# Keys and queries of an attention and expert block, split and placed by halves

### What is the reference?

```python
def _L0_ffn_ref(x, ...):                  # D_MODEL 128, 16 heads of 8, 4 experts, 512 hidden
    q = (x @ Wq.T).reshape(b, t, N_HEADS, HEAD_DIM).transpose(0, 2, 1, 3)
    latent = layernorm(x @ Wdkv.T, ln_g, ln_b)
    k = (latent @ Wuk.T).reshape(...).transpose(0, 2, 1, 3)
    v = (latent @ Wuv.T).reshape(...).transpose(0, 2, 1, 3)
    q, k = apply_rope(q), apply_rope(k)
    scores = jnp.einsum('bhqd,bhkd->bhqk', q, k) / np.sqrt(HEAD_DIM)
    scores = jnp.where(causal, scores, -jnp.inf)
    attn = jax.nn.softmax(scores, axis=-1)
    x = x + (attention out) @ Wo.T
    logits = rmsnorm(x, norm2_w) @ gate_w.T + gate_b
    onehot = one_hot(argmax(logits))
    h = relu(einsum('btd,ehd->bteh', x, W1) + b1)
    return x + einsum('btd,bte->btd', einsum('bteh,edh->bted', h, W2) + b2, onehot)

x = x + 0.5 * _L0_ffn_ref(_layernorm(x), ...)
x = x + _L0_attn_ref(_layernorm(x))
x = x + 0.5 * _L0_ffn_ref(_layernorm(x), ...)
```

### Which lines change?

- The leading parts and rests of queries and keys are made by halves of 256 tokens: add, mask and subtraction of one half, then of the other. The add, which stood right behind the rotary products, is part of the split now.
- In item 0 all placements and copies are done by halves too (`PUT_Q0`, `PUT_Q0b`, ...); in item 1 only that of the keys of group 0. A new stream "h" in MERGE holds the second halves.
- The maxima of the first pass wait for first halves only, those of the second pass for the second halves. In the third pass the first group takes its "early" units (256 keys) before its "late" ones (512 keys).
- The turned product of keys and queries is one product with a widened weight instead of two of 64 columns.
- In the expert chain the choice's small operations are interleaved with those of the normed input, and the first hidden product waits for the high mask alone; its low product waits for the low mask.

```diff
@@ -84,7 +84,8 @@
 
 
 MAX_KINDS = (("01",), ("2", "3"), ("late", "early"))
-MAX_UNITS = tuple(tuple((kind, GROUP * g + pair) for g in range(NG) for kind in kinds for pair in range(GROUP)) for kinds in MAX_KINDS)
+MAX_UNITS = tuple(tuple((kind, GROUP * g + pair) for g in range(NG) for kind in (kinds if g or kinds[0] != "late" else kinds[::-1]) for pair in range(GROUP))
+                  for kinds in MAX_KINDS)
 MAX_TILES = {"01": ((0, 0, 0), (1, 0, 128)), "2": ((0, 0, 0),), "3": ((1, 0, 0),),
              "late": ((1, 0, 0),), "early": ((0, 0, 0),)}
 N_MAX = tuple(len(units) for units in MAX_UNITS)
@@ -139,6 +140,9 @@
 MID = (("mid_moments", 1), ("mid_norm", 1), "T_U1", "DOTS1", ("esim", 1), "DOTS2", ("av", 1),
        ("esim", 2), "DOTS3", ("av", 2), ("esim", 3), ("av", 3), ("attend", 0), ("attend", 1))
 FRONT = ("T_X", "moments", "LATENT", "zn", "T_Z", "K", "KTURN", ("split_k", 0))
+
+
+SECOND_HALF = ((("split_k", 1), ("split_q", 1), *(f"PUT_{s}{g}b" for g in range(NG) for s in "QK")), (("split_k", 1), "PUT_K0b"))
 QUERY = (("norm", "T_N", "Q", "QTURN", ("split_q", 0)), ("norm", "T_OWN", "Q", "QTURN", ("split_q", 0)))
 RESIDUAL = (("u",), ("u", "ROWS"))
 CHAIN = ("T_O", "WO", "T_X2", "LOGIT", "FROW", "CHOSEN", "split_x", *(("mask", e) for e in range(NE)))
...
@@ -193,20 +199,20 @@
     return [x if len(x) == 3 and isinstance(x, tuple) else (*x, item) if isinstance(x, tuple) else ("work", x, item) if x[0].isupper() else (x, 0, item) for x in names]
 
 
-STREAMS = "fqurawxmtspoceg"
+STREAMS, BY_ITEM = "fqurawxmtspocegh", "fqurawxgh"
 
 
 MERGE = """
-ff17fq5ff860qffqqqsfggggmmtgg3mmwmtu2mtswggmmmmmmmmtmtpsmm4mwmtstmtmmmpstpttpstspssptpxtxmtsxstsspss
-wcsspcpssspcsppcxcpoccoccpepeeeeeeeeeeeeeeccecceeeeeceeceeceeececcecoeeeeeaoeeeeeeeeceeeeeeeeeeceeee
-eeeeeaeeaeaeffarafarfffarafffffffffffqfqfqqqffgfsgggmmmgmgumgtmmtmsmmtustgmmmptsmtpmsmtsptspsppspppp
-cccccccocoeeceeeeceeeeeeeeceeeeeeeeeeeeeeeeeee
+ff17fq5ff860qffqqqsfgghghgmhmtghg3mmwmtu2mtswggmhmhmmmhmmhmtmthpsmhm4mwmtstmtmmmpstpttpstspssptpxtxm
+tsxstsspsswcsspcpssspcsppcxcpoccoccpepeeeeeeeeeeeeeeccecceeeeeceeceeceeececcecoeeeeeaoeeeeeeeeceeeee
+eeeeeceeeeeeeeeaeeaeaeffarafarfffarafffffffffffqfqfqqqffgfhsghggmmmgmgumgtmmtmsmmtustgmmmptsmtpmsmts
+ptspsppsppppcccccccocoeeceeeeceeeeeeeeceeeeeeeeeeeeeeeeeee
 """
 
 
 def schedule():
 
-    rest = {name: iter([e for item in range(N_ITEM if name in "fqurawxg" else N_PASS) for e in events_of(name, item)]) for name in STREAMS}
+    rest = {name: iter([e for item in range(N_ITEM if name in BY_ITEM else N_PASS) for e in events_of(name, item)]) for name in STREAMS}
     setup = {"1": ("work", "CENTER", 0), "0": ("work", "LATENT_W", 0), "3": ("idle", 0, 0), "4": ("gate", 0, 0), "2": ("work", "OWN", 0),
              "5": ("affine", 0, 0), "6": ("wq", 0, 0), "7": ("place", 0, 0), "8": ("place", 1, 0)}
     out = [setup[x] if x in setup else next(rest[x]) for x in "".join(MERGE.split())]
@@ -295,13 +301,13 @@
             return Signal(sem(name), per)
 
 
-        wq = sb("wq", [P, P])
+        wq = sb("wq", [P, P + P // 2])
         wdkv = sb("wdkv", [P, LAT])
         centering = sb("centering", [P, P])
         wdkv_centered = sb("wdkv_centered", [P, LAT])
         wukv_raw = sb("wukv_raw", [LAT, 2 * P])
         lat_affine = sb("lat_affine", [LAT, P])
-        wk = sb("wk", [P, P])
+        wk = sb("wk", [P, P + P // 2])
         wv = sb("wv", [P, P])
         wo = sb("wo", [P, P])
         gate = sb("gate", [P, NE])
...
@@ -773,11 +785,11 @@
                 act.wait_ge(gather_ready, s + 1)
                 nc.scalar.activation(put_at[s][:, :, :, :].bitcast(F32R), put_raw[s][:, :, :, :], ACT.Copy).then_inc(put_ready[s], 1)
 
-            def round_leading(item, s):
-
-                cols = (QUERIES[item], T)[s]
-                act.wait_ge(*leading_ready[s].at(item, 1))
-                nc.scalar.activation(parts[:, s, 0, 0:cols].bitcast(F32R), rope_b[s][:, 0:cols], ACT.Copy).then_inc(leading_rounded[s].sem, 1)
+            def round_leading(item, s, h):
+
+                cols = slice(T // 2 * h, T // 2 * (h + 1))
+                act.wait_ge(*leading_ready[s].at(item, h + 1))
+                nc.scalar.activation(parts[:, s, 0, cols].bitcast(F32R), rope_b[s][:, cols], ACT.Copy).then_inc(leading_rounded[s].sem, 1)
 
             def residual_input(item):
 
...
@@ -842,16 +854,18 @@
                         act.wait_ge(*filled(item - 1, f"T_OUT{pairs}"))
                     copy(item, k, oT_raw[:, pairs, :], half)
                 elif k.startswith("PUT_"):
-                    s, g = "QK".index(k[4]), int(k[5:])
+                    s, g = "QK".index(k[4]), int(k[5])
+                    cols = slice(0, T) if item and s and g else half_of(k)
                     if s == 0:
-                        copy(item, k, qs[item][:, g, :].bitcast(F32R), half if item else whole)
+                        copy(item, k, qs[item][:, g, cols].bitcast(F32R), half)
                     else:
 
                         i = bank_of(item, k)
                         if item == g == 0:
                             act.wait_ge(tables, 16 * 4)
                         act.wait_ge(*filled(item, k))
-                        nc.scalar.activation(ks[:, g, :].bitcast(F32R), W[i][:, :], ACT.Identity, bias=minus_at[:, 0:1]).then_inc(w_free[i].sem, 1)
+                        nc.scalar.activation(ks[:, g, cols].bitcast(F32R), W[i][:, 0:cols.stop - cols.start], ACT.Identity, bias=minus_at[:, 0:1])\
+                            .then_inc(w_free[i].sem, 1)
                 elif k == "CHOSEN":
                     copy(item, k, chosen[:, :], half)
                 elif k.startswith("T_U"):
@@ -941,17 +955,10 @@
 
                 def emit(bank):
                     pe.matmul(bank[:, 0:cols], high, x_high, start=True, stop=False)
+                    if c % NC == 0:
+                        pe.wait_ge(*mask_ready.at(item, c // NC + 1))
                     pe.matmul(bank[:, 0:cols], high, x_low, start=False, stop=False)
                     return pe.matmul(bank[:, 0:cols], low, x_high, start=False, stop=True)
-                return emit
-
-            def turned_product(weight, rhs):
-
-                def emit(bank):
-                    for half in range(2):
-                        h0, h1 = P // 2 * half, P // 2 * (1 - half)
-                        last = pe.matmul(bank[h1:h1 + P // 2, 0:rhs.shape[1]], weight[:, h0:h0 + P // 2], rhs, start=True, stop=True)
-                    return last
                 return emit
 
             def by_token(src, weight, cols, tiles=NT):
@@ -971,13 +978,11 @@
                     return last
                 return emit
 
-            def put(item, s, g):
-
-                cols = (QUERIES[item], T)[s]
+            def put(s, g, cols):
 
                 def emit(bank):
                     for part in range(SPLIT):
-                        last = pe.matmul(bank[:, 0:cols], put_at[s][:, part, g, :].bitcast(F32R), parts[:, s, part, 0:cols].bitcast(F32R),
+                        last = pe.matmul(bank[:, 0:cols.stop - cols.start], put_at[s][:, part, g, :].bitcast(F32R), parts[:, s, part, cols].bitcast(F32R),
                                          start=(part == 0), stop=(part == SPLIT - 1))
                     return last
                 return emit
@@ -1113,18 +1118,18 @@
                     if item == 0:
                         pe.wait_ge(wq_scaled, 1)
                     pe.wait_ge(*read_out(item, "T_OWN" if item else "T_N"))
-                    return product(wq[:, :], own_nT[:, :] if item else nT[:, :])
+                    return product(wq[:, 0:P], own_nT[:, :] if item else nT[:, :])
                 if name == "T_Z":
                     return turned_as_made(lambda t: zn[:, t, :], [(t, zn_made.at(item, t + 1) if t < NT - 1 else read_out(item, "LATENT")) for t in range(NT)])
                 if name == "K":
                     if item == 0:
                         pe.wait_ge(*read_out(0, "LATENT_W"))
                     pe.wait_ge(*read_out(item, "T_Z"))
-                    return product(wk[:, :], znT[:, :])
+                    return product(wk[:, 0:P], znT[:, :])
                 if name == "QTURN":
-                    return turned_product(wq[:, :], own_nT[:, :] if item else nT[:, :])
+                    return product(wq[:, P // 2:], own_nT[:, :] if item else nT[:, :])
                 if name == "KTURN":
-                    return turned_product(wk[:, :], znT[:, :])
+                    return product(wk[:, P // 2:], znT[:, :])
                 if name == "V":
                     pe.wait_ge(*read_out(item, "T_Z"))
                     if item == 0:
@@ -1169,13 +1174,14 @@
                     pe.wait_ge(*read_out(item, "T_X2"))
                     return by_token(x2T, gate[:, :], NE, TILES)
                 if name.startswith("PUT_"):
-                    s, g = "QK".index(name[4]), int(name[5:])
+                    s, g = "QK".index(name[4]), int(name[5])
```

(112 more changed lines are left out.)

### What does the profiler show before the change?

How to read it: one execution, slowest core, us unless ns; L and a number is a source line. 1 busy time by engine, 2 the same in 40 slices (tenths; PEclk the granted TensorE clock), 3 DMA queues, 4 the chain that set the end, 5 groups by cost and what they waited for, 6 DMA issues and landing times.

```text
span 212.1 us, 3848 instructions; the slowest of 8 cores (208.0 to 212.1 us)
## 1 busy us (share of the span) xinstructions
PE 177.9 (84%) x1360; PEld 117.4 (55%) x1372; DVE 121.0 (57%) x471; ACT 92.0 (43%) x173; POOL 49.5 (23%) x123
## 2 busy tenths in 40 slices
PE   2799899579888888888999997789898879677994
PEld 1544466223343445568989965645444545445994
DVE  4459499898859454352383146365779694345110
ACT  3250734300414789746455626213344636512452
POOL 7690002500203315500201031014000536420000
PEclk9999999956799999999999999979999999999799
DMA  2579200000000000000000000000000000000000
GB/s 60 122 140 297 64 3 2 0 0 3 2 0 0 3 0 5 0 0 3 0 5 0 0 3 0 0 0 0 3 0 2 2 3 0 3 0 0 0 3 25
DMA packets 3770, 3.97 MB, mean 19 GB/s; under 512 B 1572, under 2 KB 3240, under 8 KB 3496
## 3 DMA queue, kind: packets, MB, share of 16 engines
q1 hardware_dynamic: 3752, 3.74, 7.3%
HBM read 3.60 MB, written 0.13 MB: 18 GB/s over the span
## 4 chain that ended last, share of the span: by engine, by line
PE 43%; DVE 29%; issue 12%; ACT 11%; DMA 2%; POOL 1%; SPq 0%; DVEq 0%; ACTq 0%; POOLq 0%
DVE score L1475 11%; PE score L1260 8%; ACT pT L808 6%; PE work L1200 6%; PE work L1065 4%; PE score L1223 2%; PE work L961 2%; PE score L1242 2%; PE score L1200 2%; PE work L943 2%; DVE row_max L1475 2%; DMA wdkv<-in_WdkvT 2%; PE work L945 2%; PE work L944 2%; PE work L929 1%
## 5 line engine op out<-in xcount | busy, mean ns | idle before, releaser
L808 ACT ACTIVATE pT<-score 128x768 f32<-128x768 f32 (+2 forms) x40 | 30.1, 814 | 31.2 <-PE score L1242 31.1
L1475 DVE CUSTOM_DVE_ANT_0 score<-score,mask_q 128x128 f32<-128x128 f32 (+3 forms) x64 | 29.2, 524 | 4.6 <-PE score L1223 4.6
L1260 PE MATMUL score<-w,hid 128*128 128x128 f32 x192 | 31.3, 288 | 0.3 <-ACT hid L901 0.2
L1260 PEld LDWEIGHTS score<-w,hid 128*128 128x128 f32 x192 | 26.0, 196 | 1.3 <-ACT hid L901 1.1
L901 ACT ACTIVATE hid<-work,b 128x256 f32<-128x256 f32 x38 | 18.0, 475 | 18.5 <-PE work L945 18.4
L1200 PE MATMUL work<-mask_q,ident_b 128*128 128x512 bf16 x77 | 24.0, 454 | 0.5 <-issue 0.4
L1223 PE MATMUL score<-ks,qs 32*128 32x256 f32 (+3 forms) x96 | 17.1, 440 | 6.6 <-DVE row_max L1475 4.1
L676 POOL TENSOR_SCALAR_AFFINE_SELECT pT<-pT 128x256 f32<-128x256 f32 x32 | 12.3, 418 | 36.7 <-ACT pT L808 36.7
L1475 DVE CUSTOM_DVE_ANT_0 score<-score,own_mask 128x512 f32<-128x512 f32 (+1 forms) x32 | 16.9, 590 | 4.4 <-PE score L1223 4.3
L1065 PE MATMUL work<-pT,v 128*32 128x256 f32 (+3 forms) x320 | 17.1, 336 | 1.2 <-DVE pT L1502 1.0
L696 POOL TENSOR_TENSOR pT<-pT,own_keep 128x128 int32<-128x128 int32 (+1 forms) x21 | 11.0, 553 | 26.1 <-ACT pT L808 26.1
(11 more groups left out here) (252 smaller groups left out, 301.8 us busy)
## 6 DMA issues: line engine op xcount, KB each, us to landing
hid<-in_W1T SPq DMA_DIRECT2D x1, 1024.0 KB
w<-in_W2T SPq DMA_DIRECT2D x1, 1024.0 KB, 10.9
x_rows<-in_x SPq DMA_DIRECT2D x1, 256.0 KB, 3.0
cos<-in_cos SPq DMA_DIRECT2D x1, 256.0 KB, 4.3
turned_sin<-in_sin SPq DMA_DIRECT2D x2, 128.0 KB, 4.3
own_cos<-in_own_cos SPq DMA_DIRECT2D x1, 128.0 KB, 10.5
own_turned_sin<-in_own_sin SPq DMA_DIRECT2D x2, 64.0 KB, 9.9
pick_own<-in_pick_own SPq DMA_DIRECT2D x1, 128.0 KB, 9.1
```

What stands on the lines that cost most here:

```text
L808: nc.scalar.activation(dst, src, ACT.Exp, scale=SCALE).then_inc(sc_free[i].sem, 1)
L1260: last = pe.matmul(accum_y[:, t * P:(t + 1) * P], hid[:, c % 4, t * P:(t + 1) * P], w2[:, c, :], start=False, stop=(c == NCH - 1 and t == ...
L1475: ins = V_.tensor_tensor_reduce(SC[i][:, j, to:to + cols], SC[i][:, j, to:to + cols], masks[:, T - cols:T], 1.0, LOWEST, ALU.add, ALU.max, ...
```

### How fast was the old version?

| of the kernel before | |
|---|---|
| median of 3 runs | 214.09 us |
| time of the profiled execution | 213.88 us |
| span of its slowest core (core 6) | 212.1 us |
| spans of the 8 cores | 208.0 to 212.1 us |
| busy, share of the span: PE / DVE / ACT / POOL | 84% / 57% / 43% / 23% |
| chain that ended last: PE / DVE / issue / ACT | 43% / 29% / 12% / 11% |
| one key placement on PE, 128x512, two products | 0.71 to 0.74 us |
| copy of 128x512 placed keys on ACT | 0.70 us |

### What happened to the run time?

Slower: a run takes 2.3% more time than it did.

| | before | after |
|---|---|---|
| median of 4 runs each | 213.99 us (212.92 to 214.26) | 221.55 us (218.21 to 223.66) |
| ratio, 95% interval | | 1.0231 (1.0192 to 1.0269) |
| profiled execution; span of its slowest core | 213.88; 212.1 us | 219.76; 218.0 us |
| spans of the 8 cores | 208.0 to 212.1 us | 210.2 to 218.0 us |
| lowest granted clock among the cores | 0.952 | 0.922 |

The medians are over all executions; the ratio leaves out those in which one die was over 1% longer than the other at a lower clock, or which took over 1.5% more than the fastest of their kernel (after: 219.76 and 218.21 are left).

The account below looks back on a forecast made before the run. The prediction took VectorE to set the pace where the change acts. It summed -0.6 us (first batch), +0.4 (second batch) and -0.35 (experts) to about -0.55 us, giving 213.5 us, range 212.3 to 214.7.

Parts of the forecast that it names:

- First batch: Keys and queries of the first block: halves bring the first maximum 1.0 us earlier; 0.6 us survives ScalarE's eight added copies.
- Second batch: Keys and queries of the second block: first maximum 0.6 us later, partly won back by shorter first maxima; 0.4 us lost.
- Expert chain: Experts: first hidden product starts before the low mask, winning 0.35 us on the chain at the end, nothing in earlier passes.
- The single turned product: Turned product of keys and queries made as one: no saving that the prediction could see.
- The way to slower: Earlier first maxima wait for ScalarE's added copies; first batch's 0.6 us lost, second loses 0.6 us: 214.4 us; slower given 0.26.

### Why was the prediction wrong?

It forecast 213.5 us, 0.55 us faster, in a range of 212.3 to 214.7; the kernel is 2.3% slower. The step that failed is the sum itself: it adds up three changes to the path at full clock and puts TensorE's clock at nothing, without a reason. The main cause of the loss: splitting and placing keys and queries by halves makes the granted clock of TensorE fall to half, for 6.8 us in the first batch (the keys and queries of the first block) and 3.4 to 10.2 us in the second (those of the second block), on about half of the cores each, and the slowest core sets the time. Its clock averaged 0.922 in the profiled execution, against 0.952 before. It is shown by taking the halves out and by feeding TensorE: with no halves anywhere the kernel took 214.79 us (1.0002 of before) and had neither stretch; with halves in one batch alone, the stretch of that batch alone was there; with 13 more dummy products (products whose result nothing uses) on TensorE and all halves kept, both stretches were gone and the loss fell from 2.3% to 0.7%. Core by core, 9 of 16 have the first stretch in the two kernels with halves in the first batch and no added dummies, and none of 48 in the other six kernels; 13 of 24 have the second in the three kernels with halves in the second batch, and none of 40 in the other five. What it is about the halves, the smaller products, the waits between them or the shifted times, was not separated.

What a stretch costs is read by aligning the same event on two cores. In the first batch of the kernel after the 32nd read of a maximum came at 44.2 us where the clock fell (core 2) and at 41.6 where it held (core 3): 2.6 us for 6.8 us at half clock. In the second batch core 3 of the kernel after, with 10.2 us at half clock, began the keys' rotary products 1.23 us ahead of core 6, which had none there (146.00 against 147.23 us), and its first exponential 3.14 us behind (165.66 against 162.52): 4.4 us. The Trainium skill, "TensorE: Matmul & The Clock Gate", section "Terms", puts the penalty at the throttled time times the share of pulses left out, so 3.4 and 5.1 us here by its rule (an estimate); the trace lies under it in both batches, at 2.6 and 4.4 us.

The slowest core (0) was 10.05 us behind core 1 of the kernel before at the end, and of the two new stretches it has the first batch's alone. Half-clock stretches make 10.6 us of it, each read as the growth of the lag across it: 3.0 us from 27.1 us on; 2.9 from 44.2 on, where the old stretch lasts 13.7 us instead of 6.8; 3.1 for two between 133 and 150 us; 1.55 from 201 on. The rest comes out 0.5 us to the good only because core 1 of the kernel before has a stretch of its own from 162.5 us on and loses 1.2 us there; without it the rest costs some 0.7 us. Of these only the first was isolated by a run. Why the others are longer here, or more, is open: stretches at 130 to 150 us occur without halves too (at 130 and 140 us on two cores of the kernel with no halves). And the first alone is not a loss for certain: with halves in the first batch only, four cores had it in an execution of 213.33 us, beside 214.35 of the kernel before.

At equal clock the loss is small: over the executions that the ratio takes in, cores with a clock of 0.950 to 0.953 take 212.2 us before (61 of them, run beside the kernels of the experiments) and 212.9 us after (5, from 212.0 to 213.7), some 0.7 us more.

Step by step:

- *First batch: first maximum 1.0 us earlier, 0.6 us survive.* Half right. On cores whose clock held it came some 1.5 us earlier (23.94 against 25.48 us) and 1.3 us were left at the first exponential (34.7 against 36.0). But only 0.1 to 0.3 us were left at 54 us. The lead went at the end of the half-clock stretch that both kernels have from 43 us on; it begins at the same time, 42.9 and 43.0, so work that comes earlier probably lies deeper in it (not tested). And where the clock fell at 25 to 27 us, the batch lost instead.
- *Second batch: first maximum 0.6 us later, 0.4 lost.* The mechanism held: ScalarE rounds the second half and copies the values first, and the first maximum comes 0.36 us later after the keys' add (4.50 against 4.14 us). The loss was mis-sized: on core 6, whose clock held there, the lag behind core 1 of the kernel before grew from 1.39 us at the keys' first rotary product (147.23 against 145.84) to 2.15 at the first exponential (162.52 against 160.37), so 0.76 us; nothing was won back. The fall of the clock, 4.4 us on core 3, was not in the sum.
- *Expert chain: 0.35 us won, nothing in the earlier passes.* Wrong in its second half. The last pass won 0.24 us, but the one-hot comes later, and that delayed the first pass's hidden blocks by 0.2 us and their end, behind the second pass's choice, by 0.35 us more; with this part and the turned product alone the ratio was 1.0002.
- *The single turned product saves nothing.* Nothing in the runs speaks against it.
- *The way to slower: ScalarE's copies make 214.4 us.* It was not that way. The missing term was the clock: the page before showed it near half in one slice, and dummy products stood all over the schedule. The prediction mentions neither; that the dummies hold the clock up is what the 13 added ones show, as both new stretches went with them.

### What carries over to other kernels?

Where a schedule holds dummy products to keep TensorE's clock up, cutting real products into smaller ones, with new waits between them, can be a change to the clock, too: compare the granted clock of every core, stretch by stretch, before crediting a shorter path. On eight cores each core meets the fall or not on its own, and the slowest sets the time, so what a fall costs depends on what else the slowest core meets: with halves in both batches all four executions were 4 to 10 us over the kernel before, with halves in the first batch only two of four were under 213.4 us. Adding dummies there gave back two thirds, while an old stretch at half clock got longer.

### What did the runs show of the hardware that was not expected?

- The same instructions at the same time kept the clock on one core and lost it on another: at 25 to 27 us cores 3, 4 and 6 of the changed kernel stayed at 2.4 GHz, the other five fell to 1.2 GHz, although TensorE's records are the same to within 0.1 us up to the fall on cores 2 and 3.
- The clock fell without a long wait. Ahead of the fall at 152.2 us on core 3 TensorE's only listed waits from the keys' first half on were 0.71 and 0.51 us. The Trainium skill, "TensorE: Matmul & The Clock Gate", section "A second HAM failure mode: psum-queue depth-cycling", tells of short idles between groups of products with which the clock oscillates; the trace has such idles ahead of this fall, but no run varied them alone, and core 1 of the kernel before, with 0.65 us ahead of its first key placement, kept its clock.
- The profile's busy share did not announce it: from 21 to 25 us, ahead of the fall, TensorE was busy 3.53 of 4 us on core 2 of the changed kernel, and 3.37 of 4 on core 2 of the kernel before, which kept its clock there. From 148 to 152 us it was 3.10 on core 3 of the changed kernel, which fell, and 3.18 on core 1 of the kernel before, which did not.
